# Listed edges' fields sent to all lanes by DMA instead of by matmuls

### Which function is being tuned?

```python
q = (x[sub] @ Wq.T + bq).reshape(-1, HEADS, DK)
k = (x[obj] @ Wk.T + bk).reshape(-1, HEADS, DK)
att = ((q * k).sum(-1) / np.sqrt(DK)).T
scores = zeros((HEADS, n, n)).at[:, sub, obj].set(att)
scores = where(adj == 0, -inf, scores)
scores = scores.at[:, di, di].set(1e-07)
attn = softmax(scores, axis=2)
out = layernorm(x + (attn.sum(axis=0) / HEADS) @ x)
```

### What does the change do?

No value is spread by TensorE any more. As the list is made, its source column goes to a table in memory (`src_table`), one row for each tile; as a tile's scores are made, its 11 fields (8 scores, source, key, number) go to `field_table`. GpSimd issues these stores and the loads that bring a row of a table back to all 128 lanes: the fields (11 x 128 values in each lane, an edge's fields side by side) ahead of the row maxima, the source row ahead of the sums and ahead of the corrected rows. The matrix that picks each listed edge's row in the lookup was a one-hot matrix by edge, transposed on TensorE; it is now made directly by comparing each lane's number with the source row, after the coefficients of the last group (`mark_home`). The 11 matmuls of the fields, 4 of the source column and 2 transposes go, with the copies out of PSUM that followed them.

```diff
-        spread_sb = pair_space[:, (HEADS + 1) * P:(HEADS + 4) * P]
+        src_row, look_row = (pair_space[:, (HEADS + i) * P:(HEADS + i + 1) * P] for i in (1, 2))
+        fields = x_space[:, 0].rearrange("p t h -> p (t h)")[:, 0:P * (HEADS + 3)].rearrange("p (e f) -> p e f", f=HEADS + 3)
         same, younger, apart, pair_out = (pair_space[:, (HEADS + i) * P:(HEADS + i + 1) * P] for i in (4, 5, 6, 7))
-        hot, look = younger, apart
+        look_lane, look = younger.bitcast(I32), apart
...
-                pool.wait_ge(att_made, a + 1)
                 nc.gpsimd.tensor_copy(ends[:], edge_sb[:, bass.ds(a, 1)].rearrange("p o c -> p (o c)"))
+                nc.gpsimd.tensor_copy(src_out[:], src[:, bass.ds(a, 1)])
                 pool.drain()
                 gather(x_src, x, 0).then_inc(ends_in, 16)
                 gather(x_obj, x, 1).then_inc(ends_in, 16)
-                pool.drain()
+                pool.dma_start(src_table[bass.ds(a, 1)].rearrange("o p -> p o"), src_out[:]).then_inc(src_sent, 16)
+                pool.wait_ge(src_sent, 16 * a + 16)
+
+                pool.wait_ge(fields_made, a + 1)
+                pool.sem_inc(fields_seen, 1)
+                pool.dma_start(field_table[bass.ds(a, 1)].rearrange("o p f -> p (o f)"), field_out[:]).then_inc(field_sent, 16)
+
+                pool.wait_ge(field_sent, 16 * a + 16)
+                pool.sem_inc(fields_seen, 1)
+
+            def spread_row(dst, a):
+                return pool.dma_start(dst, src_table[bass.ds(a, 1)].rearrange("o p -> (o p)").partition_broadcast(P))
+
+            with pool.Fori(0, tiles) as b:
+
+                pool.wait_ge(field_room, b + 1)
+                pool.sem_inc(fields_seen, 1)
+                pool.dma_start(fields.rearrange("p e f -> p (e f)"),
+                               field_table[bass.ds(b, 1)].rearrange("o p f -> (o p f)").partition_broadcast(P)).then_inc(spread, 16)
+            with pool.Fori(0, tiles) as a:
+
+                pool.wait_ge(row_room, a + 1)
+                pool.sem_inc(fields_seen, 1)
+                spread_row(src_row, a).then_inc(row_in, 16)
...
             gather(g_src, g_table, 0, g_ends).then_inc(g_src_in, 16)
             with pool.Fori(0, tiles) as a:
+
+                pool.wait_ge(look_room, a + 1)
+                pool.sem_inc(fields_seen, 1)
+                spread_row(look_row, a).then_inc(look_in, 16)
+
+            pool.wait_ge(sums_made, 1)
+            with pool.Fori(0, tiles) as a:
+                spread_row(src_row, a).then_inc(part_row_in, 16)
...
+            nc.vector.scalar_tensor_tensor(src[:], src[:], 1.0, valid[:], ALU.add, ALU.mult)
+            dve.drain()
+            nc.vector.tensor_scalar(src[:], src[:], -1.0, None, ALU.add)
+            dve.drain()
+            nc.vector.scalar_tensor_tensor(key[:], src[:], float(N), key[:], ALU.mult, ALU.add)
+            dve.drain()
             nc.vector.memset(att, 0.0).then_inc(listed, 1)
...
-                                        ALU.mult, ALU.mult).then_inc(att_made, 1)
+                                        ALU.mult, ALU.mult)
+                dve.drain()
+                nc.vector.tensor_copy(field[:, 0:HEADS], heads(att, a))
+                nc.vector.tensor_copy(field[:, HEADS:HEADS + 1], one(src, a))
+                nc.vector.tensor_copy(field[:, HEADS + 1:HEADS + 2], one(key, a))
+                nc.vector.tensor_copy(field[:, HEADS + 2:HEADS + 3], one(seq, a))
+                dve.drain()
+                nc.vector.tensor_copy(field_out[:], field[:]).then_inc(fields_made, 1)
 
             dve.drain()
 
...
 
 
             with dve.Fori(0, tiles) as b:
-                nc.vector.tensor_copy(field[:, 0:HEADS], heads(att, b))
-                nc.vector.tensor_copy(field[:, HEADS:HEADS + 1], one(src, b))
-                nc.vector.tensor_copy(field[:, HEADS + 1:HEADS + 2], one(key, b))
-                nc.vector.tensor_copy(field[:, HEADS + 2:HEADS + 3], one(seq, b))
-                dve.drain()
-                nc.vector.tensor_copy(field_out[:], field[:]).then_inc(fields_made, 1)
-                dve.wait_ge(spread, b + 1)
-                nc.vector.tensor_copy(spread_sb, ps_b[:, 0:3 * P])
-                dve.drain()
+                dve.wait_ge(spread, 16 * b + 16)
+                dve.sem_inc(row_seen, 1)
                 with dve.Fori(0, tiles) as a:
-                    nc.vector.tensor_scalar(same, spread_sb[:, 0:P], one(src, a), None, ALU.is_equal)
-                    nc.vector.tensor_scalar(younger, spread_sb[:, 2 * P:3 * P], one(seq, a), None, ALU.is_lt)
+                    nc.vector.tensor_scalar(same, fields[:, :, HEADS], one(src, a), None, ALU.is_equal)
+                    nc.vector.tensor_scalar(younger, fields[:, :, HEADS + 2], one(seq, a), None, ALU.is_lt)
                     dve.drain()
                     nc.vector.tensor_scalar(apart, same, -LOWEST, LOWEST, ALU.mult, ALU.add)
 
-                    nc.vector.scalar_tensor_tensor(pair_out, spread_sb[:, P:2 * P], one(key, a), younger,
+                    nc.vector.scalar_tensor_tensor(pair_out, fields[:, :, HEADS + 1], one(key, a), younger,
                                                    ALU.is_equal, ALU.mult, accum_out=tile_cnt[:, 0:1])
                     nc.vector.scalar_tensor_tensor(pair_att[:, HEADS], same, 1.0, younger,
                                                    ALU.mult, ALU.mult, accum_out=tile_cnt[:, 1:2])
                     dve.drain()
-                    for i in range(2):
-                        nc.vector.tensor_tensor(pair_att[:, 4 * i:4 * i + 4], ps_a[:, i].rearrange("p (h e) -> p h e", e=P),
-                                                apart.unsqueeze(1).to_broadcast([P, 4, P]), ALU.add)
+                    nc.vector.tensor_tensor(pair_att[:, 0:HEADS], fields[:, :, 0:HEADS].rearrange("p e h -> p h e"),
+                                            apart.unsqueeze(1).to_broadcast([P, HEADS, P]), ALU.add)
                     nc.vector.tensor_tensor(one(twins, a), one(twins, a), tile_cnt[:, 0:1], ALU.add)
                     nc.vector.tensor_tensor(one(elders, a), one(elders, a), tile_cnt[:, 1:2], ALU.add)
                     dve.drain()
...
                     dve.drain()
                     nc.vector.tensor_tensor(heads(row_top, a), heads(row_top, a), tile_top[:, 0:HEADS], ALU.max)
                     dve.drain()
+                dve.sem_inc(field_room, 1)
...
-        def offer_sources(dve, a, offered):
-
-            nc.vector.tensor_copy(field_out[:, 0:1], one(src_wide, a)).then_inc(offered, 1)
-
-        def take_sources(dve, a, spread):
-
-            dve.wait_ge(spread, a + 1)
-            nc.vector.tensor_copy(spread_sb[:, 0:P], ps_b[:, 0:P])
-            dve.drain()
-
         def edge_sums(dve, tiles):
 
             dve.wait_ge(exp_made, 1)
...
             nc.vector.tensor_tensor(p_edge[:, :, 0:HEADS], p_edge[:, :, 0:HEADS],
                                     once[:].unsqueeze(2).to_broadcast([P, ET, HEADS]), ALU.mult)
             dve.drain()
-            take_sources(dve, 0, row_spread)
             with dve.Fori(0, tiles) as a:
 
-                offer_sources(dve, a + 1, row_field)
+                dve.wait_ge(row_in, 16 * a + 16)
+                dve.sem_inc(row_seen, 1)
                 with dve.Fori(0, tiles) as b:
                     n = a * tiles + b
-                    nc.vector.tensor_scalar(pair_out, spread_sb[:, 0:P], one(src, b), None, ALU.is_equal)
+                    nc.vector.tensor_scalar(pair_out, src_row, one(src, b), None, ALU.is_equal)
                     dve.drain()
                     nc.vector.tensor_copy(p_field[:], heads(p_edge, b)).then_inc(sum_ready, 1)
                     dve.wait_ge(sum_done, n + 1)
                     nc.vector.tensor_tensor(heads(row_sum, a), heads(row_sum, a), ps_b[:, P:P + HEADS + 1], ALU.add)
                     dve.drain()
-                take_sources(dve, a + 1, row_spread)
-
-        def mark_lane(dve, a):
-
-            nc.vector.tensor_scalar(home_i[:, 0:1], edge_sb[:, bass.ds(a, 1), 0], P - 1, None, ALU.bitwise_and)
-            dve.drain()
-            nc.vector.tensor_copy(home[:, 0:1], home_i[:, 0:1])
-            dve.drain()
-            nc.vector.tensor_scalar(hot, lane[:], home[:, 0:1], None, ALU.is_equal).then_inc(hot_made, 1)
-
-        def mark_block(dve, a):
-
-            nc.vector.tensor_scalar(home_i[:, 1:2], edge_sb[:, bass.ds(a, 1), 0], P.bit_length() - 1, None,
+                dve.sem_inc(row_room, 1)
+            dve.sem_inc(sums_made, 1)
+
+        def mark_home(dve, a):
+
+            dve.wait_ge(look_in, 16 * a + 16)
+            nc.vector.tensor_copy(look_lane, look_row)
+            nc.vector.tensor_scalar(block_i[:], edge_sb[:, bass.ds(a, 1), 0], P.bit_length() - 1, None,
                                     ALU.logical_shift_right)
             dve.drain()
-            nc.vector.tensor_copy(home[:, 1:2], home_i[:, 1:2])
-            dve.drain()
```

(112 more changed lines are left out.)

### Where does the old version spend its time?

The page is one execution under the profiler, slowest core; times in us unless marked ns, Lnnn a source line. Parts: engine busy times, 40 slices in busy tenths (PEclk is TensorE's granted clock), DMA queues, the critical chain, the costliest instruction groups (busy, mean ns, idle before and its releaser), DMA issues.

```text
span 473.3 us, 6231 instructions
## 1 busy us (share of the span) xinstructions
PE 462.4 (98%) x2234; PEld 212.6 (45%) x2234; DVE 310.1 (66%) x560; ACT 244.2 (52%) x390; POOL 135.3 (29%) x114
## 2 busy tenths in 40 slices
PE   8999999999999999999999999999999999999994
PEld 3344444444444444444454444444454444444441
DVE  6889999952947725747577437741559570795565
ACT  2453777724694932952328427840428580665302
POOL 1003888887888875000020000000002000010012
PEclk9999999999999999999999999999999999999998
DMA  8969999573494984882229957960407691672345
GB/s 277 352 230 420 355 352 332 188 246 106 133 380 136 367 293 119 291 332 89 90 97 332 388 249 271 347 271 1 158 21 245 252 372 62 238 244 77 89 114 155
DMA packets 32721, 107.35 MB, mean 227 GB/s; under 512 B 4850, under 2 KB 4975, under 8 KB 24754
## 3 DMA queue, kind: packets, MB, share of 16 engines
q1 hardware_dynamic: 20338, 86.87, 50.1%
q10 hardware_dynamic: 8912, 17.57, 10.3%
q0 software_dynamic: 3440, 2.51, 3.8%
HBM read 90.05 MB, written 17.30 MB: 227 GB/s over the span
## 4 chain that ended last, share of the span: by engine, by line
PE 85%; DVE 6%; DMA 3%; ACT 2%; issue 2%; SPq 1%; DVEq 0%
PE ps_g L1284 32%; PE ps_g L1285 32%; PE ps_g L1205 6%; PE ps_a L1205 3%; DMA adj_raw<-adj_t 3%; PE ps_a L1335 2%; PE ps_g L1302 1%; PE ps_b L1205 1%; PE ps_cnt L1205 1%; PE ps_g L1301 1%; DVE x_lo L611 1%; ACT sel L1084 1%; DVE row_max L618 1%; SPq L341 1%; ACT x_hi L1063 1%
## 5 line engine op out<-in xcount | busy, mean ns | idle before, releaser
L1284 PE MATMUL ps_g<-x_hi,sel 128*128 128x512 f16 x736 | 278.9, 379 | 0.7 <-ACT sel L1084 0.7
L1285 PE MATMUL ps_g<-x_lo,sel 128*128 128x512 f16 x736 | 278.9, 379 | 0.0
L1084 ACT ACTIVATE sel<-ind,down 128x512 bf16<-128x512 bf16 x246 | 155.2, 708 | 101.9 <-DVE ind L579 76.0
L400 POOL DMA_INDIRECT adj_val_space<-adj_t,adj_index_space x80 | 119.0, 1487 | 64.6 <-DVE adj_index_space L645 40.5
L1284 PEld LDWEIGHTS ps_g<-x_hi,sel 128*128 128x128 bf16 x736 | 72.1, 98 | 86.7 <-ACT sel L1084 1.2
L1285 PEld LDWEIGHTS ps_g<-x_lo,sel 128*128 128x128 bf16 x736 | 72.0, 98 | 85.7 <-issue 0.7
L579 DVE TENSOR_SCALAR ind<-adj_raw 128x2048 bf16<-128x2048 f32 x62 | 77.2, 1247 | 18.3 <-ACT sel L1084 9.6
L596 DVE TENSOR_TENSOR count<-count,ind 128x2048 bf16<-128x2048 bf16 x50 | 61.2, 1225 | 1.6
L1063 ACT ACTIVATE x_hi<-x_space,up 128x512 f16<-128x512 f32 x32 | 20.8, 712 | 39.1 <-DVE up L629 39.1
L515 DVE SCALAR_TENSOR_TENSOR y_row<-g_row,w_off,x_row 128x512 f32<-128x512 f32 x28 | 20.7, 740 | 22.3 <-ACT x_row L1132 13.9
L427 POOL COPY ends<-edge_sb 128x2 int32<-128x2 int32 x1 | 0.2, 183 | 106.1 <-DVE row_top L791 106.1
(11 more groups left out here) (258 smaller groups left out, 350.4 us busy)
## 6 DMA issues: line engine op xcount, KB each, us to landing
adj_raw<-adj_t SPq DMA_DIRECT2D x62, 1024.0 KB, 7.0
x_row<-x SPq DMA_DIRECT2D x8, 1024.0 KB, 5.6
x_space<-x SPq DMA_DIRECT2D x7, 1024.0 KB, 14.3
g_table<-g_row ACTq DMA_DIRECT2D x7, 1024.0 KB, 4.7
out<-y_row ACTq DMA_DIRECT2D x7, 1024.0 KB, 10.1
adj_raw<-adj_t SPq DMA_DIRECT2D x8, 256.0 KB, 5.3
adj_val_space<-adj_t,adj_index_space POOLq DMA_INDIRECT x80, 4.9
row_table<-x_row ACTq DMA_DIRECT2D x1, 1026.0 KB, 7.8
```

The costliest lines, as they stand in the source:

```text
L400: pool.indirect_dma_start(out=adj_val[:, c:c + 1], out_offset=None, in_=adj_flat, in_offset=bass.IndirectOffsetOnAxis(ap=adj_index[:, c:c ...
L1084: nc.scalar.activation(sel[:, s % SEL_BUFS, t], ind[:, s % IND_BUFS, t], ACT.Copy, scale=down[:, n:n + 1]).then_inc(sel_made, 1)
L1284: nc.tensor.matmul(ps_g[k][:], w, x_hi[:, n], start=(n == 0), stop=False)
L1285: last = nc.tensor.matmul(ps_g[k][:], w, x_lo[:, n], start=False, stop=(n == NT - 1))
```

### What were the times without the change?

| what | before |
|---|---|
| median of 3 runs | 475.12 us |
| profiled execution, its own time / its span | 475.02 us / 473.3 us |
| PE busy (matmuls) | 462.4 us, 98% |
| DVE busy | 310.1 us, 66% |
| ACT busy | 244.2 us, 52% |
| POOL busy | 135.3 us, 29% |
| chain that ended last, share of PE | 85% |
| granted TensorE clock, mean | 0.995 |

### What was predicted before the run?

The prediction took TensorE to bound the kernel where the change acts, its matmuls following without a wait from group 5 to the last bank. 475.1 less 3.7 us gave 471.4 us, range 470.6 to 473.4 us.

### Did it help?

Change in run time: -0.65%.

The changed kernel took 471.06 us in the median (8 runs, 470.76 to 473.27), the kernel before 475.02 us beside it (8 runs, 473.71 to 475.98). The ratio is 0.9935, with a 95% interval from 0.992 to 0.995: faster by 2.4 to 3.8 us. The two medians are 3.96 us apart, a little more than that: three of the changed kernel's eight runs took 471.5 to 473.3 us, the other five 470.8 to 471.2 us, so the size of the gain is known to about 1 us only. A second set, on another occasion, gave 471.60 against 474.65 us, ratio 0.9943 (0.9925 to 0.9961).

A forecast was written before the change was run, and what follows sets the result against it.

The forecast's parts named there:

- The size: TensorE's chain: 11 field broadcasts, 4 of the source column and 2 transposes removed, 17 times 0.22 us, 3.7 us less.
- The new path: Fields through memory by two DMA trips: landing at 344.5 to 348 us, about 2.4 us of slack before the sums.
- The lookup in group 7: Lookup matrix made after the last coefficients, about 1.3 us of work, just before TensorE: no wait or a few tenths.
- nothing is added: On TensorE, where the change acts: the change adds no work there, so nothing was set against the 3.7 us.
- The strongest way to the other side: Group 6: fields land near 355 us, VectorE 8 us late with the masks, about 478 us; chance of slower 0.09.

### Why was the prediction right, and what it missed?

**The main cause.** The kernel became faster because 17 operations of TensorE (15 broadcasts and 2 transposes, 128 columns each) left a chain in which TensorE hardly ever waits. From the first products of the scores to its last matmul it needed 143.01 us before and 139.45 us after; with 17 spare operations of the same shape put back, whose results nobody used, it needed 143.01 us again, and the kernel took 474.93 us, ratio to before 1.0008 (0.9997 to 1.002). VectorE's savings and the way through memory were all present in that run, so they bring nothing by themselves.

**The size.** The prediction took 0.22 us for each of 17 operations, as it held a broadcast and a transpose alike to be two passes of TensorE, and came to 3.7 us. The traces give 3.56 us: a broadcast is two matmul instructions, 0.22 us, but a transpose is only one, 0.11 to 0.12 us, and 32 instructions went (2234 to 2202), not 34. The time that it named, 471.4 us, is 0.3 us from the measured 471.06 us, which is in part luck, as the step that failed shows.

**The new path.** It put the landing of the edges' fields between 344.5 and 348 us, from two trips through memory; VectorE began with them at 345.23 us, after a store of 2.4 us and a load of 5.8 us. It put the slack at about 2.4 us; measured by delaying the fields it is about 3 us. With the load made twice they came 4.3 us later, TensorE waited 1.0 us, and its time from the scores to its last matmul grew by 1.5 us; with a slow load they came 7.8 us later, it waited 4.5 us, and that time grew by 5.2 us.

**The lookup in group 7.** It expected the lookup matrix, which VectorE now makes by a comparison in place of TensorE's transpose, just ahead of TensorE. VectorE had it done at 437.69 us and the operation that uses the product waited 1.19 us for TensorE, and TensorE has no wait there.

**The step that failed: "nothing is added".** The prediction priced what left TensorE and what moved around the fields, but put at nothing the three VectorE operations that moved into the making of the list in group 4. They are 0.68 us of work, 0.97 us with drains, at a place where TensorE was already waiting 0.7 us for a scaled chunk of the matrix; its wait became 1.6 us. From the list's counts to the first products of the scores it took 84.92 us before and 85.89 us after. So the change gave back 0.97 us of its 3.56. With these operations moved out of that chain, and the source column stored between the list and the fields, the wait was 0.7 us and the stretch 84.93 us again, and the kernel took 470.60 us, ratio 0.9913 (0.9895 to 0.9931).

**Where the total was luck.** By TensorE's own times the change is worth 3.56 less 0.97, or 2.6 us, and the measured ratios, 0.9935 and 0.9943, are 3.1 and 2.7 us; the prediction had 3.7. In the profiled executions 0.77 us came from the end: behind TensorE's last matmul it took 6.35 us against 7.12 us before, and all of the difference is in the landing of the last store, since the way to its issue is 3.88 us in both. Nothing shows that the change shortens it: of six traces with the changed code at the end five had 6.31 to 6.37 us and one, with the source column stored just behind the fields, 7.04 us, and of the kernel before there is one trace only. Its cause stays open.

**The strongest way to the other side** was a late landing of the fields, with 478 us. It is real as a mechanism, but did not occur in the change itself. One variant of the changed kernel, which stored the source column just behind the fields, made it by accident: with these 128 pieces of 4 bytes sent 1.2 us ahead of the fields' load, the load took 12.6 in place of 5.8 us, TensorE waited 2.0 and 2.5 us in group 6, and the kernel took 475.89 us, ratio 1.0029 (1.001 to 1.0047). With the same store sent 20 us earlier the load took 4.5 us. The whole gain hangs on a path with about 3 us to spare. The Trainium skill, page "DMA: Bandwidth & Descriptors", section "Issuing engines are not separate DMA queues", says that DMAs of all issuing engines run on the same 16 engines and interleave, and its section "Specifications" puts full rate at 512 bytes and more for a transfer. The measured slow store, 0.5 KB in 8.5 us, agrees with the second in kind, but the size of the pieces is not all of it: the store of the fields, 128 pieces of 44 bytes, landed in 2.4 us. No run here shows which of the two made the load behind the slow store slow.

### What carries over to other kernels?

Where the chain of waits is one engine's instructions back to back, work that leaves that engine is worth its time in the chain, and a detour through memory costs nothing as long as it lands inside the slack: work that slack out, or measure it by making the trip twice. Count the instructions of what leaves in the trace, and do not take one operation's price for another's: a transpose was half a broadcast here. Then look at every operation that the change moves ahead of a signal, however small: 0.68 us of VectorE in front of a chunk that TensorE was already waiting for cost 0.97 us. And when a transfer with little slack is on its way, keep small scattered stores from going out just ahead of it.

### What did the runs show that I had not expected?

- The addition of the scores, 1024 elements in each lane, took 1.98 us when it read the scores 44 bytes apart in SBUF; the kernel before did the same addition from PSUM, with neighbouring elements, in two halves of 1.29 us in all. These two differ in the memory as well as in the step; the comparisons read SBUF both times, and those of 128 elements went from 0.28 to 0.33 us, the multiplied one from 0.35 to 0.43 us. It cost nothing here, as VectorE then waited 3.67 us for TensorE. The Trainium skill, page "SBUF — State Buffer", section "Door 1: The DMA port swizzle", says that accesses which leave a 16-byte line at every step pay for it; the measured slowing of strided reads agrees.
- A load of 704 KB that gives every lane the same 5.5 KB took 4.5 to 5.8 us, less than the median 7.3 us of the 1024 KB loads of the matrix in the changed kernel, but 12.6 us behind the scattered store.
